# Five of eight groups of x loaded a second time in turned layout, with the mean added before the products and 1/std applied behind them

### What is the reference?

```python
h = relu((x - mean(x)) / sqrt(var(x) + 1e-5))            # over the 256 features of a row
mask = adj > 0                                            # 4096 x 4096
agg = mask @ h / max(rowsum(mask), 1)
self_f = h @ W_self + b_self
nb_f = agg @ W_nb + b_nb
out = x + relu(concat([self_f, nb_f]) @ W_comb + b_comb)
```

### What does the change do?

Groups 0 to 2 stay as they were, but for who waits for what. For groups 3 to 7, x is loaded twice: in rows, into the still unused `raw` buffers, for the moments only, and turned (features on partitions) into `xs`. The negated means are stored to DRAM by ScalarE's queue as single 4-byte elements (1,024 for groups 3 and 4, 1,536 for groups 5 to 7) and read back by GpSimd's queue, spread over all partitions (256 KB a group). VectorE adds them to the turned x and ScalarE takes relu. The result is the operand of `make_z` and `make_s`, with no transpose and no copy out of PSUM. 1/std is worked out once for all five groups, stored (2,560 elements) and spread in the same way. z gets it as ScalarE's scale, one activation for each 128 rows; s gets it as a VectorE product with the spread tile. The bias of s moves into `add_self` at the end. The loads of `raw` 1 to 3 now wait for the moments, and the conversions and mask sums stand in another order. Banks 4 to 7 are fixed for z and s of the late groups.

```diff
-SUMS = {2: 0, 4: 1, 5: 2}
+LATE = 3
+LATER = 5
+CONVERSIONS = ((), (0,), (1,), (2, 3), (4,), (5,), (6, 7), ())
+SUMS = {2: 0, 4: 1, 6: 2, 7: 3}
 RAWS = 4
...
         rescale = stage[:, 3200:3328]
         wn_first = stage[:, 3328:3840].rearrange("p (c n) -> p c n", c=KC)
 
+        def raw_half(step, i):
+            return raw[:, step, i * 1024:(i + 1) * 1024].bitcast(F32)
+
+        x_rows = [xs[:, g, :] for g in range(LATE)] + [raw_half(1 + (g - LATE) // 2, (g - LATE) % 2)
+                                                       for g in range(LATE, GROUPS)]
+        rstd_wide = h_t[:, :, :, :].rearrange("p r c n -> p (r c) n")
+
         late = parts[:, :, :, :, :].rearrange("p r o s n -> p (r o s n)")
         x_wide = late[:, 0:2048].rearrange("p (h e n) -> p h e n", h=2, e=2)
         comb_wide = late[:, 2048:4096].rearrange("p (q n) -> p q n", q=4)
         def turn_bank(n):
             return bank[4 + n % 4]
 
+        def z_bank(g, side):
+            return turn_bank(6 * g + 2 + side) if g < LATE else bank[4 + side]
+
         def s_bank(g, half):
-            return bank[half] if g == 0 else turn_bank(6 * g + 6 + half)
+            if g in (0, 2):
+                return bank[g + half]
+            return turn_bank(6 * g + 6 + half) if g < LATE else bank[6 + half]
+
+        def h_of(g):
+            return h_t[:, g % 2] if g < LATE else xs[:, g, :].rearrange("p (c n) -> p c n", c=KC)
+
+        def rstd_slot(g):
+            return (g - LATE + 2) % 4
 
         def product_out(b, p):
             if b == 0:
...
         @block.sync
         def _(sp):
             def load_x(g):
-                sp.dma_start(xs[:, g, :], x_nat[g]).then_inc(x_landed[g], 16)
+                sp.dma_start(x_rows[g], x_nat[g]).then_inc(x_landed[g], 16)
+
+            def load_turned(g):
+                sp.dma_start(xs[:, g, :], x_turned[g - LATE]).then_inc(turned_landed[g], 16)
 
             def load_raw(step):
                 if step >= RAWS:
             load_x(0)
             sp.dma_start(near, w_near).then_inc(near_landed, 16)
             sp.dma_start(own_w, w_own).then_inc(own_landed, 16)
-            for g in range(1, 4):
+            for g in range(1, 6):
                 load_x(g)
+            load_turned(3)
             load_raw(0)
-            load_x(4)
+            load_x(6)
+            load_x(7)
+            load_turned(4)
+            sp.wait_ge(moments_ready, 5)
             load_raw(1)
-            load_x(5)
+            load_turned(5)
+            sp.wait_ge(moments_ready, 7)
             load_raw(2)
-            load_x(6)
+            load_turned(6)
+            sp.wait_ge(moments_ready, 8)
             load_raw(3)
-            load_x(7)
+            load_turned(7)
             for step in range(RAWS, 2 * UNITS):
                 load_raw(step)
...
                     pool.wait_ge(rstd_ready, 2 * g + i + 1)
                 nc.gpsimd.tensor_tensor(shift[:, g, :], mean_neg[:], rstd[:, g, :], ALU.mult).then_inc(shift_ready, 1)
 
+            def late_normaliser():
+                pool.wait_ge(moments_ready, GROUPS)
+                late = slice(LATE, GROUPS)
+                m = moments[:, late]
+                nc.gpsimd.tensor_tensor(late_a[:, late], m[:, :, :, 1], m[:, :, :, 4], ALU.subtract)
...
+                    pool.wait_ge(late_newton_ready, 3 * i + 3)
+                    nc.gpsimd.tensor_tensor(target[:, late], late_a[:, late], late_guess[:, late],
+                                            ALU.mult).then_inc(late_rstd_ready, 1)
+                    pool.wait_ge(late_rstd_ready, i + 1)
+
+            def spread_mean(g):
+                if g >= LATER:
+                    pool.wait_ge(mean_added, g - LATER + 1)
+                pool.dma_start(mean_wide[:, (g - LATE) % 2, :],
+                               mean_dram[g:g + 1].broadcast_to([P, COLS])).then_inc(mean_landed[g], 16)
+
+            def spread_rstd(i, first_g, n):
+                slot = rstd_slot(first_g)
+                pool.dma_start(rstd_wide[:, slot:slot + n, :],
+                               rstd_dram[first_g:first_g + n].rearrange("(o g) n -> o g n", o=1)
+                               .broadcast_to([P, n, COLS])).then_inc(rstd_landed[i], 16)
+
+            nc.gpsimd.memset(late_half[:], -0.5).then_inc(late_half_ready, 1)
             nc.gpsimd.memset(steep_bias[:], -STEEP).then_inc(steep_ready, 1)
             nc.gpsimd.memset(zero_col[:], 0.0).then_inc(zero_ready, 1)
             nc.gpsimd.memset(half_neg[:], -0.5).then_inc(half_neg_ready, 1)
...
             nc.gpsimd.tensor_tensor(guess[:, 0, :], var_eps[:], half_neg[:], ALU.pow).then_inc(guess_ready, 1)
-            for g in range(1, GROUPS):
+            for g in range(1, LATE):
                 normaliser(g)
+            pool.wait_ge(mean_stored[0], 16)
+            spread_mean(3)
+            spread_mean(4)
+            late_normaliser()
+            pool.wait_ge(mean_stored[1], 16)
+            spread_mean(5)
+            pool.wait_ge(rstd_stored, 16)
+            pool.wait_ge(s_in_psum, 4)
+            spread_rstd(0, 3, 2)
+            spread_mean(6)
+            pool.wait_ge(s_in_psum, 6)
+            spread_rstd(1, 5, 2)
+            spread_mean(7)
+            pool.wait_ge(s_ready, 8)
+            spread_rstd(2, 7, 1)
 
             pool.wait_ge(low_ready, GROUPS)
             pool.dma_start(x_out(0), x_t[:, :, :, x_cols(0)]).then_inc(xt_landed, 16)
-            pool.wait_ge(s_in_psum, 2 * GROUPS)
...
                                          bias=shift[:, g, k:k + 1], scale=rstd[:, g, k:k + 1]).then_inc(h_ready, 1)
 
             def take_z(g):
+                if g >= LATE:
+                    act.wait_ge(late_rstd_ready, 2)
                 for side in range(2):
                     o = B21 if side else B11
                     act.wait_ge(z_in_psum, 2 * g + side + 1)
                     if g >= 2 and side == 0:
                         act.wait_ge(low_ready, g - 1)
-                    nc.scalar.copy(parts[:, g % 2, o:o + 2, :, :],
-                                   turn_bank(6 * g + 2 + side)[:, :].rearrange("p (s h n) -> p h s n", s=2, h=2)
-                                   ).then_inc(z_ready, 1)
+                    if g < LATE:
+                        nc.scalar.copy(parts[:, g % 2, o:o + 2, :, :],
+                                       z_bank(g, side)[:, :].rearrange("p (s h n) -> p h s n", s=2, h=2)
+                                       ).then_inc(z_ready, 1)
+                    else:
+                        for s in range(2):
+                            q = 2 * side + s
+                            last = nc.scalar.activation(parts[:, g % 2, o:o + 2, s, :],
+                                                        z_bank(g, side)[:, s * D:(s + 1) * D]
+                                                        .rearrange("p (h n) -> p h n", h=2), ACT.Identity,
+                                                        bias=zero_col[:, 0:1], scale=rstd[:, g, q:q + 1])
+                        last.then_inc(z_ready, 1)
+
+            def make_h(g):
+                act.wait_ge(mean_added, g - LATE + 1)
+                nc.scalar.activation(xs[:, g, :], xs[:, g, :], ACT.Relu, bias=zero_col[:, 0:1]).then_inc(late_h_ready, 1)
+
+            def store_means(i, first_g, end_g):
+                act.wait_ge(mean_ready, i + 1)
+                act.dma_start(mean_dram[first_g:end_g].rearrange("g (q p) -> p g q", p=P),
+                              late_mean[:, first_g:end_g, :], allow_slow_non_contiguous=True).then_inc(mean_stored[i], 16)
+
+            def store_rstd():
+                act.wait_ge(late_rstd_ready, 2)
+                act.dma_start(rstd_dram[LATE:GROUPS].rearrange("g (q p) -> p g q", p=P),
+                              rstd[:, LATE:GROUPS, :], allow_slow_non_contiguous=True).then_inc(rstd_stored, 16)
 
             def take_high(g):
                 act.wait_ge(t_ready, g + 1)
...
             act.wait_ge(ws_folded, 1)
             nc.scalar.copy(ws.rearrange("p c n -> p (c n)"), ps_ws[:, :]).then_inc(ws_ready, 1)
             normalise(1)
-            act.wait_ge(cols_ready, 2)
             take_s(0, 0)
             take_s(0, 1)
             normalise(2)
+            act.wait_ge(zero_ready, 1)
+            store_means(0, LATE, LATER)
             take_z(1)
             take_high(0)
-            for g in range(1, GROUPS):
-                if g > 1:
-                    take_z(g)
-                if g + 2 < GROUPS:
-                    normalise(g + 2)
-                take_high(g)
-                take_s(g, 0)
-                take_s(g, 1)
+            take_s(1, 0)
+            take_s(1, 1)
+            convert(0)
+            store_means(1, LATER, GROUPS)
+            make_h(3)
+            for g in range(2, GROUPS):
+                take_z(g)
+                take_high(g - 1)
                 for step in CONVERSIONS[g]:
                     convert(step)
+                if g < LATE:
+                    take_s(g, 0)
```

(163 more changed lines are left out.)

### What does the profiler show before the change?

One profiled execution on the slowest core, in us unless ns is written; L12 is line 12 of the kernel. 1 busy time (PEld: TensorE's weight loads), 2 busy tenths in 40 slices (PEclk: granted clock), 3 DMA queues, 4 the chain that ended last, 5 costly groups with the idle time before them and its releaser, 6 DMA issues.

```text
span 281.5 us, 4029 instructions
## 1 busy us (share of the span) xinstructions
PE 273.7 (97%) x1508; PEld 167.1 (59%) x1508; DVE 228.8 (81%) x401; ACT 179.4 (64%) x152; POOL 60.9 (22%) x163
## 2 busy tenths in 40 slices
PE   8999797999999999999999999999999999999994
PEld 8877664866866874444444444444444444468883
DVE  3786778778864879689969889998979999699876
ACT  2538977998764865585658656665865566585140
POOL 2478988860000211001011000101000000200000
PEclk9999999999999999999999999999999999999999
DMA  7996044137433499999999999999999999993022
GB/s 250 415 423 259 0 149 151 41 119 289 171 129 149 147 365 321 395 424 428 404 392 360 411 421 405 399 346 415 403 419 421 412 388 375 419 380 154 37 95 96
DMA packets 14404, 82.86 MB, mean 294 GB/s; under 512 B 1776, under 2 KB 2288, under 8 KB 6192
## 3 DMA queue, kind: packets, MB, share of 16 engines
q1 hardware_dynamic: 11808, 73.93, 66.9%
q0 software_dynamic: 2576, 8.67, 7.8%
HBM read 78.38 MB, written 4.21 MB: 293 GB/s over the span
## 4 chain that ended last, share of the span: by engine, by line
PE 79%; POOL 8%; DVE 3%; issue 3%; DMA 3%; ACT 3%; SPq 0%; DVEq 0%
PE bank L801 58%; PE bank L780 9%; PE bank L756 6%; PE bank L747 5%; DMA xs<-x_nat 3%; POOL guess L304 2%; PE bank L736 1%; POOL square_sum L294 1%; DVE w_all L609 1%; ACT xs L364 1%; ACT mask L394 1%; POOL newton_a L308 1%; POOL newton_a L314 1%; POOL newton_b L311 1%; DVE w_all L612 1%
## 5 line engine op out<-in xcount | busy, mean ns | idle before, releaser
L801 PE MATMUL bank<-mask,ops 128*128 128x512 f16 (+1 forms) x896 | 171.1, 352 | 0.0
L394 ACT ACTIVATE mask<-raw,steep_bias 128x2048 f16<-128x2048 int32 x64 | 125.5, 1997 | 45.5 <-PE bank L801 37.0
L801 PEld LDWEIGHTS bank<-mask,ops 128*128 128x128 f16 x896 | 87.4, 98 | 82.1 <-issue 0.6
L527 DVE TENSOR_TENSOR mask<-mask 128x1024 f16<-128x1024 f16 x32 | 22.0, 686 | 14.9 <-ACT mask L394 14.9
L756 PE MATMUL bank<-h_t,w_all 128*128 128x512 f32 x64 | 29.2, 597 | 3.0 <-ACT parts L373 3.0
L780 PE MATMUL bank<-mask,ops 128*128 128x256 f16 x224 | 25.4, 273 | 0.0
L747 PE MATMUL bank<-w_all,h_t 128*128 128x256 f32 x112 | 25.3, 379 | 0.0
L780 PEld LDWEIGHTS bank<-mask,ops 128*128 128x128 f16 x224 | 21.8, 98 | 5.2 <-issue 2.9
L355 POOL DMA_DIRECT2D out<-parts x12 | 6.5, 546 | 85.0 <-DVE parts L622 85.0
L747 PEld LDWEIGHTS bank<-w_all,h_t 128*128 128x128 f32 x112 | 21.0, 190 | 4.0 <-issue 0.7
L532 DVE TENSOR_TENSOR mask<-mask 128x1024 f16<-128x1024 f16 x32 | 22.2, 693 | 1.1
(11 more groups left out here) (113 smaller groups left out, 212.3 us busy)
## 6 DMA issues: line engine op xcount, KB each, us to landing
raw<-adj_t SPq DMA_DIRECT2D x64, 1024.0 KB, 8.0
xs<-x_nat SPq DMA_DIRECT2D x8, 512.0 KB, 10.1
parts<-x_t POOLq DMA_DIRECT2D x3, 1024.0 KB, 8.9
out<-parts POOLq DMA_DIRECT2D x8, 256.0 KB, 6.6
h_t<-rd_dram POOLq DMA_DIRECT2D x3, 512.0 KB, 8.2
out<-parts SPq DMA_DIRECT2D x4, 256.0 KB, 2.1
mask<-w_own SPq DMA_DIRECT2D x1, 515.0 KB, 6.3
mask<-w_near SPq DMA_DIRECT2D x1, 512.0 KB, 4.1
```

What stands on the lines that cost most here:

```text
L394: nc.scalar.activation(mask[:, u % RING, A11:A22 + 1, s * COLS:(s + 1) * COLS], raw[:, step % RAWS, :].rearrange("p (q n) -> p q n", q=4), ...
L527: nc.vector.tensor_tensor(m[:, S1], m[:, A21], m[:, A22], ALU.add).then_inc(s1_ready, 1)
L801: last = nc.tensor.matmul(product_out(b, p), ops[:, o, t, part, :], mask[:, u % RING, slot, left:left + WIDTHS[b]], start=(t == 0 and part ...
```

### What were the times without the change?

| what | value |
|---|---|
| time, median of 3 runs (range) | 282.93 us (282.86 to 286.51) |
| profiled execution: time, span | 283.24 us, 281.5 us |
| PE busy, whole span | 273.7 us (97%) |
| DVE, ACT, POOL busy | 228.8 us (81%), 179.4 us (64%), 60.9 us (22%) |
| PE busy from 30 to 40 us, from 40 to 50 us | 8.56 us, 8.42 us |
| PE busy from 50 to 100 us, from 100 to 200 us | 50.00 us, 100.00 us |
| DMA share from 30 to 60 us (three windows of 10 us) | 0.30, 0.29, 0.28 |
| ACT: one conversion of mask, one cast of ops, one copy of z, one take of s | 1997, 1678, 581, 678 ns |
| ACT: one of the four relus of a group | 592 ns |
| granted clock of TensorE | 0.998 |

### Faster or slower?

Change in run time: +10.3%.

The changed kernel takes 312.67 us (median of 4 runs, 310.74 to 314.03), the kernel before 282.91 us beside it. The ratio is 1.103, with a 95% interval of 1.098 to 1.108. The profiled execution has a span of 310.1 us, 28.6 us more than before.

The account below looks back on a forecast made before the run. TensorE was taken to bound the kernel; the late s product of group 4 made it 4.8 us slower, and about 2 us allowed for lighter DMA load left 2.6 us slower: 285.5 us, range 276 to 292 us.

Parts of the forecast that it names:

- What bounds the kernel: TensorE, idle only 1.44 and 1.58 us up to the first stage's end, so what it saves or loses reaches the end.
- The gain: On TensorE: five sets of transposes, 4.4 us, and two waits, 3.0 us, taken away; at best 7.4 us.
- five sets of transposes: TensorE's transposes that the change takes away, about 0.87 us each, 4.4 us together.
- two waits: TensorE's idle times of 1.44 and 1.58 us for ScalarE's take of z, which the change can close: 3.0 us.
- Where the waits would be: TensorE loses 4.7 us before group 3, and the s product of group 4 starts 6.5 us late.
- The first trip: Means through DRAM from 24.3 us: store 6.1, spread 8.2, addition and relu 2.2 us; group 3 ready at about 40.7 us.
- their row: The profile row from which the prediction took 8.2 us for a spread read back from DRAM.
- When 1/std is stored: At 46.7 us, after about 6 us of ScalarE's work: z, high part, conversion and s.
- the second trip: 1/std through DRAM from 46.7 us: 6.1 and 8.2 us, plus 1.3 us on VectorE, ready at 62.3 us.
- The way to the other side: Trips of about 9.5 us: group 3 ready at 36 us, 1/std at 52.8 us, no wait to speak of, 277 us.
- a loss of 4.8 us: The s product of group 4 6.5 us late, less 1.7 us for the two sets of transposes that follow.
- the lighter load: DMA less loaded during the trips than where the rows were taken: about 2 us allowed, leaving 2.6 us slower.

### Why was the prediction wrong?

**What bounds the kernel.** The prediction said that TensorE bounds it in the first stage, and that what TensorE loses there reaches the end. That was right: waits and slow products of 36.1 us, less 7.4 us won, make 28.7 us, and the spans differ by 28.6 us.

**The gain.** It gave 4.4 us for five sets of transposes and 3.0 us for two waits. That was right: with these 7.4 us the account closes. Even with the stores packed (each partition's values side by side, 128 pieces a store) most of it went again, 3.9 us into waits and 1.8 us into slow products, and the kernel took 282.55 us against 282.98 us before.

**Where the waits would be.** It named both places: the z product of group 3, waiting for the mean, and the s product of group 4, waiting for 1/std. Both came up there, with 14.19 and 18.07 us.

**The main cause: how long a trip takes. This is the step that failed.** The prediction took 14.3 us for each trip, 6.1 us for a store and 8.2 us for a spread, with the store's time from a 4 KB store of the kernel before. It then took off about 2 us because DMA would be less loaded. That store went out on GpSimd's queue in pieces of 16 bytes, the new ones on ScalarE's queue in pieces of 4 bytes, and the prediction mentioned their 2,560 pieces without giving them a price. The first trip took 24.1 us (23.5 to 47.6 us), of it 15.7 us the store; the second took 33.1 us (49.5 to 82.6 us), of it 23.1 us the store. With the three stores packed into 128 pieces each, which leaves the values under other columns and the work the same, the same bytes landed in 5.8, 8.9 and 3.7 us, and the kernel took 282.55 us instead of 312.67 us. The layout of these stores is the cause of the whole loss: 30.1 us. Whether it is the number of pieces or their lying 512 bytes apart no run tells. The spreads were near their row, 8.6 and 10.4 us against 8.2 us.

The Trainium skill ("DMA: Bandwidth & Descriptors", Rules for kernel authors) says that a non-contiguous last dimension becomes one descriptor per element and should be made contiguous. The trace agrees with the count (5,168 packets for 20 KB), and the packed stores with the advice.

**When 1/std is stored.** The prediction put about 6 us of ScalarE's work ahead of this store and had it at 46.7 us; it had no term for GpSimd, which works 1/std out. The store was issued at 49.55 us, as soon as GpSimd was done (49.52 us) and ahead of that work of ScalarE, which started at 49.92 us. GpSimd took 8.6 us and started only at 40.9 us, since in its program order the wait for the first store, landed at 39.2 us, comes first; the moments that it needs were there at 30.5 us. So the slow first store delayed the second trip as well, and that the forecast start came within 3 us is luck. The other order on GpSimd was not tried.

**Loads and stores in each other's way.** The prediction treated load as something that slows a store a little. It works both ways. From 28 to 39 us the changed kernel moved 43 GB/s and the one with packed stores 292 GB/s. And the stores of the means grew from 8.7 and 13.5 us with the loads of adj held back to 15.7 and 32.4 us beside them (the second also beside the store of 1/std). The Trainium skill ("DMA: Bandwidth & Descriptors", Issuing engines are not separate DMA queues) says that DMAs of all issuing engines run on the same 16 DMA engines and interleave there; the runs agree, as one store of 2,560 pieces by ScalarE, added to the kernel before, took the core's traffic, mostly loads issued by SyncE, from 421 to 80 GB/s.

**Three stores, one queue.** The prediction priced the second trip as if it ran alone. The second store of the means was issued at 31.0 us and landed at 63.4 us, beside the store of 1/std (49.5 to 72.6 us). When only 1/std was packed, that store of the means took 7.3 us less. Against all three packed, the means alone in 4-byte pieces cost 10.3 us, 1/std alone 12.6 us, and both together 30.1 us.

**The clock.** The prediction had no term for it. After each long wait the granted clock was 0.50, and the products that followed took 1.7 and 2.1 us longer, 3.8 us in all.

**The way to the other side.** It said that with trips of 9.5 us each no wait would be left and the time would be 277 us (its own gain of 7.4 us in full would make 275.5 us). With stores packed and the loads of adj held back as well, the first wait did go, but the kernel still took 282.17 us (ratio 0.997, 0.995 to 1.000): TensorE reached the next group earlier and waited there for 1/std, 1.39 and 3.42 us. By this trace the limit of the design is then the chain on GpSimd behind the last moments (30.7 to 44.7 us) and the second trip. A shorter chain was not tried.

**The sums.** The steps of the first trip (24.3, 6.1, 8.2 and 2.2 us) add up to 40.8 and not 40.7 us, and a loss of 4.8 us less about 2 us for the lighter load is 2.8 and not 2.6 us. Neither slip matters beside the 30.1 us.

### What carries over to other kernels?

- Price a DMA by its pieces too, not by its bytes alone: with the loads held back, 4 KB in 1,024 single values took 8.7 us and in 128 pieces 1.4 us. Let each partition write its values side by side. The other operands must then be permuted to fit, which was not tried here.
- A slow small DMA is paid twice, by whoever waits for it and by every load on the same engines. A stretch of low GB/s with loads pending is the sign of it; the busy share of the DMA engines is not, as it stayed at 1.06 beside 80 GB/s.
- Before a short chain of engines is replaced by a trip through DRAM, see what else is on that path: shortening the first trip here only moved the wait to the second.

### What did the runs show of the hardware that I had not expected?

- Single 4-byte pieces written to DRAM by ScalarE's queue took 8.5 and 8.8 ns each from issue to landing (1,024 in 8.7 us, 1,536 in 13.5 us, no load of adj beside them), but 5.7 ns each in a store of 2,560 (14.6 us) added to the kernel before. It is no fixed rate.
- The DMA engines were done with the 1,024 pieces 2.4 us after the issue and then idle (share 0.00 from 26 to 32 us); the store landed only at 32.5 us. What fills that time stays open.
- 2,560 such pieces under full load of adj took 62.9 us, four times as long as on quieter queues (14.6 us), and the traffic beside them fell from 421 to 80 GB/s.
- A store also delays one issued before it: the second store of the means took 32.4 us with 2,560 pieces behind it, and 25.1 us with 128. Both went through ScalarE's queue; a second queue was not tried.
- With the loads held back, GpSimd's chain for 1/std took 14.0 us (30.7 to 44.7 us), though the same chain took 8.6 us in the changed kernel (40.9 to 49.5 us). Single steps of about 0.2 us took up to 1.9 us. VectorE was 80% busy in the first of these stretches (30 to 45 us) and 12% in the second (40 to 50 us). The two longest of the short steps (31.24 to 33.11 us and 39.20 to 41.09 us) end within 0.1 us of a VectorE product that reads two operands in SBUF (30.96 to 33.04 us and 38.96 to 41.01 us), which suggests that they waited for it; no run isolates this, so it stays open.
